# Two-layer graph network, edges gathered by index: stretches of 2048 edges in place of windows with gathered tails

## The diff under test

The windows become stretches. Stretch t+1 starts 2048 edges behind stretch t, or at its tile's first edge if that comes sooner, so a tile may run over the end of its stretch by up to 128 edges, and these are the first chunk of the next stretch. The one-hot group of a tile has, as its 17th, the next stretch's first chunk compared with this tile's nodes. TensorE visits that chunk twice: at the start of the next period for the old tile (`revisit`, with a fixed high and low buffer), then for its own. Only the last tile can still gather a tail, once per layer, so the load of a register and the branch on it leave all other tiles. The sums of a tile end one visit later, and the dense steps that read them move by one place. Of the last tile's own products two are placed inside its own period. The last two periods are taken out of the loop. At the start, the second stretch's place is counted from the first 2048 destinations, ahead of the search that finds the others; a minimum over running stretches replaces the scan that counted the tails landed; and the first keys and one-hots are made ahead of the flag's branch. The edge lists are padded by 2048.

```diff
+SPAN = MAIN * 128
+VIS = MAIN + 1
+OUTSIDE = 1 << 20
...
-C_OWNT, C_OWNC, C_OWN = 13, 1, ((0, 2, 5, 6), (2, 3, 5, 6))
-C_CNT, C_RCP, C_AGG, C_AGGT, C_AGGC, C_MEAN = 2, 2, 4, 4, 7, (8, 10, 11, 12)
+C_OWNT, C_OWNC, C_OWN = 13, 1, (2, 3, 6, 8)
+LAST_OWNT, LAST_OWNC, LAST_OWN = 11, 13, (14, 14)
+TAIL_AT, TAIL_VISIT = 9, 13
+C_CNT, C_RCP, C_AGG, C_AGGT, C_AGGC, C_MEAN = 3, 3, 5, 5, 8, (10, 11, 12, 13)
...
-    with eng.Fori(1, NT // 2) as i:
+    with eng.Fori(1, NT // 2 - 1) as i:
         period(2 * i, 0, i, i - 1, True, True, True)
         period(2 * i + 1, 1, i, i, True, True, True)
+    period(NT - 2, 0, NT // 2 - 1, NT // 2 - 2, True, True, True)
+    period(NT - 1, 1, NT // 2 - 1, NT // 2 - 1, True, True, True)
...
             def window(t, k, at):
                 for column, edges in ((wsrc, src), (wdst, dst)):
-                    sp.dma_start(column[:, bass.ds(t * CH, MAIN)],
-                                 edges[bass.ds(at, MAIN * 128)].rearrange("(p c) -> p c", c=MAIN)).then_inc(s_win[k], 16)
-                    sp.dma_start(column[:, bass.ds(t * CH + TAIL, 1)],
-                                 edges[bass.ds(at + MAIN * 128, 128)].rearrange("(p c) -> p c", c=1)).then_inc(s_win[k], 16)
+                    sp.dma_start(column[:, bass.ds(t * MAIN, 1)],
+                                 edges[bass.ds(at, 128)].rearrange("(p c) -> p c", c=1)).then_inc(s_win[k], 16)
+                    sp.dma_start(column[:, bass.ds(t * MAIN + 1, MAIN - 1)],
+                                 edges[bass.ds(at + 128, SPAN - 128)].rearrange("(p c) -> p c", c=MAIN - 1)).then_inc(s_win[k], 16)
             window(0, 0, 0)
...
             def load_window(t, k, j):
                 hold(sp, s_win[k], 64 * j, s_tick)
-                window(t, k, sp.value_load(starti[0:1, bass.ds(t, 1)], min_val=0, max_val=E - CAP))
+                window(t, k, sp.value_load(starti[0:1, bass.ds(t, 1)], min_val=0, max_val=E))
+            sp.wait_ge(s_second, 1)
+            load_window(1, 1, 0)
             sp.wait_ge(s_starti, 1)
...
                 gather(0, 0, c)
             hold(pool, s_rowi, 1, s_tick)
-            pool.indirect_dma_start(drow[:, :], None, dst.rearrange("(p e) -> p e", p=125),
+            pool.indirect_dma_start(drow[:, :], None, dst[0:E].rearrange("(p e) -> p e", p=125),
                                     bass.IndirectOffsetOnAxis(ap=rowi[:, 0:1], axis=0)).then_inc(s_drow, 16)
-            for c in range(EARLY, MAIN - 1):
+            for c in range(EARLY, MAIN):
                 gather(0, 0, c)
             hold(pool, s_flag, 1, s_tick)
             flag = pool.value_load(flagi[0:1, 0:1], min_val=0, max_val=1)
+            hold(pool, s_tails, 1, s_tick)
+            tail = pool.value_load(tails[0:1, 0:1], min_val=0, max_val=1)
             for L in range(2):
                 with pool.If(flag):
                     if L == 1:
...
-                    if n == 0:
-                        pool.wait_ge(s_landed, 1)
-                    tail = pool.value_load(tails[0:1, t:t + 1], min_val=0, max_val=1)
-                    for c in range(0 if n else MAIN - 1, MAIN):
-                        if c == MAIN - 1:
-                            wait(pool, s_used, n * MAIN)
+                    for c in range(0 if n else MAIN, MAIN):
+                        if t == NT - 1 and c == TAIL_AT:
+                            pool.wait_ge(s_win[0], 64 * (NT // 2 + 1))
                             with pool.If(tail):
                                 gather(L, t, TAIL)
                         if c in SPLIT:
                             wait(pool, s_low, (n - 1) * NS + SPLIT.index(c) + 1)
                         else:
-                            wait(pool, s_used, (n - 1) * MAIN + c + 1)
+                            wait(pool, s_used, (n - 1) * VIS + c + 1)
                         gather(L, t, c)
                 for q in range(LAG):
...
-                    first, last = c == 0, c == MAIN - 1
-                    if last:
-                        pe.wait_ge(s_landed, 1)
-                        tail = pe.value_load(tails[0:1, bass.ds(t, 1)], min_val=0, max_val=1)
+                    if is_last(t) and c == TAIL_VISIT:
...
+                    first, last = c == 0, is_last(t) and c == MAIN - 1
+                    if c == MAIN - 1:
...
+                def revisit(t, k):
+                    n = t + L * T
+                    pe.wait_ge(s_low, (n + 1) * NS + 1)
+                    if L == 0:
+                        pe.matmul(psC[0:PN, k, 0:2], hot[:, TAIL, 0:PN], ones2[:, :], start=False, stop=True)
+                    pe.matmul(psA[0:PN, k, :], hot[:, TAIL, 0:PN], high[:, 0, :], start=False, stop=False)
+                    pe.matmul(psA[0:PN, k, :], hot[:, TAIL, 0:PN], low[:, 0, :], start=False,
+                              stop=True).then_inc(s_used, 1)
...
+                def own(t, k, j, q):
+                    n = t + L * T
+                    if q == 0:
+                        pe.wait_ge(s_w[L], 16)
+                        wait(pe, s_z, n - 1)
+                        if L == 0:
+                            pe.wait_ge(s_xc[k], 16 * (j + 1))
+                        else:
+                            pe.wait_ge(s_fold, 2 * KC)
+                            pe.wait_ge(s_xT, t + 1)
+                    product(n, k, xT, 0, q)
...
-                    if c == C_OWNT and L == 1:
+                    if is_last(t):
+                        for q, place in enumerate(LAST_OWN):
+                            if c == place:
+                                own(t, k, j, q)
...
-                    if c in C_OWN[L]:
-                        if c == C_OWN[L][0]:
-                            pe.wait_ge(s_w[L], 16)
-                            wait(pe, s_z, n - 1)
-                            if L == 0:
-                                pe.wait_ge(s_xc[k], 16 * (j + 1))
-                            else:
-                                pe.wait_ge(s_fold, 2 * KC)
-                                pe.wait_ge(s_xT, t + 1)
-                        product(n, k, xT, 0, C_OWN[L].index(c))
+                    places = C_OWN
+                    if is_last(t):
+                        places = (0, C_AGGT + 1)
+                    for q, place in enumerate(places, KC - len(places)):
+                        if c == place:
+                            own(t, k, j, q)
...
                 def period(t, k, j, jp, chunks, dense, norms):
+                    if chunks and dense:
+                        revisit(t - 1, 1 - k)
...
+            link(v.memset(unit[:, :], 1.0))
+            link(v.memset(slack[:, :, :], OUTSIDE))
+            v.wait_ge(s_win[0], 64)
+            link(v.tensor_copy(firstf[:, :], wdst[:, 0:MAIN]))
+            link(v.tensor_scalar(firstb[:, :], firstf[:, :], float(PN), None, ALU.is_lt))
+            v.tensor_reduce(firstc[:, :], firstb[:, :], AX_X, ALU.add).then_inc(s_firstc, 1)
+            v.wait_ge(s_pfirst, 1)
+            v.tensor_copy(starti[:, 1:2], psH[0:1, 0, 0:1]).then_inc(s_second, 1)
...
+            link(v.tensor_tensor(slack[:, 0, 64:], psA[0:1, 0, 0:NT + 1], cst[0:1, C_STEP:C_STEP + NT + 1], ALU.subtract))
+            span, b = 1, 0
+            while span <= NT:
+                a, b = b, 1 if span == 1 else 3 - b
+                link(v.tensor_tensor(slack[:, b, 64:], slack[:, a, 64:], slack[:, a, 64 - span:64 - span + NT + 1], ALU.min))
+                span *= 2
+            v.tensor_tensor(starti[:, 2:NT + 1], slack[:, b, 66:], cst[0:1, C_STEP + 2:C_STEP + NT + 1], ALU.add).then_inc(s_starti, 1)
+            link(v.tensor_tensor(lag[:, :], slack[:, 0, 64:], slack[:, b, 64:], ALU.subtract))
+            v.tensor_scalar(tails[:, :], lag[:, NT:NT + 1], 0.5, None, ALU.is_gt).then_inc(s_tails, 1)
+            link(v.tensor_reduce(longest[:, :], lag[:, :], AX_X, ALU.max))
             v.wait_ge(s_pfalls, 1)
             link(v.tensor_scalar(flags[:, 0:1], psX[0:1, 0, 0:1], 0.5, None, ALU.is_gt))
-            link(v.tensor_scalar(flags[:, 1:2], longest[:, :], CAP + 0.5, None, ALU.is_gt))
...
-            for L in range(2):
-                link(v.tensor_scalar(tailf[:, 0, L * NT:(L + 1) * NT], tails[:, :], 16.0, None, ALU.mult))
-            span, b = 1, 0
-            while span < 2 * NT:
-                link(v.tensor_copy(tailf[:, 1 - b, 0:span], tailf[:, b, 0:span]))
-                link(v.tensor_tensor(tailf[:, 1 - b, span:], tailf[:, b, span:], tailf[:, b, 0:2 * NT - span], ALU.add))
-                span, b = 2 * span, 1 - b
-            v.tensor_copy(landed[:, :], tailf[:, b, :]).then_inc(s_landed, 1)
+            def keys(L, t, k, j):
+                n = t + L * (T + 1)
+                if L == 0:
+                    v.wait_ge(s_win[k], 64 * (j + 1))
+                    v.wait_ge(s_win[1 - k], 64 * (j + 1 + k))
...
+                n = t + L * T
+                first, end = g * GROUP, CH if g == GROUPS - 1 else (g + 1) * GROUP
```

(125 more changed lines are left out.)

12 lines of the change are left out of this document (5 added, 7 removed).

## The computation

```python
def layer0(x):                       # both layers share src, dst
    agg = segment_sum(x[src], dst, 6250) / maximum(count, 1)[:, None]
    h = x @ w_self.T + agg @ w_neigh.T + bias
    return relu(layernorm(h) * gamma + beta)

def layer1(x):
    h = layernorm(x) * gamma + beta
    mean = segment_sum(h[src], dst, 6250) / maximum(count, 1)[:, None]
    return relu(mean @ W_l.T + b_l + h @ W_r.T) + x

x = layernorm(x + layer0(x))
x = layernorm(x + layer1(x))
```

## The kernel as it stood

| what | before |
|---|---|
| median of 3 runs | 2092.24 us (2091.32 to 2092.89) |
| the profiled execution | 2091.99 us, span 2090.2 us |
| TensorE busy | 1878.2 us (90%) |
| GpSimd busy | 1536.6 us (74%) |
| VectorE busy | 1404.1 us (67%) |
| ScalarE busy | 1146.2 us (55%) |
| gathers of rows | 808 in layer 0, 808 in layer 1 |
| mean granted TensorE clock | 0.975 |

### Its profile

One profiled execution on the slowest core, in us unless ns is written; L12 is line 12 of the kernel. 1 busy time (PEld: TensorE's weight loads), 2 busy tenths in 40 slices (PEclk: granted clock), 3 DMA queues, 4 the chain that ended last, 5 costly groups with the idle time before them and its releaser, 6 DMA issues.

```text
span 2090.2 us, 31653 instructions
## 1 busy us (share of the span) xinstructions
PE 1878.2 (90%) x6264; PEld 1055.2 (50%) x6265; DVE 1404.1 (67%) x2948; ACT 1146.2 (55%) x2110; POOL 1536.6 (74%) x1632
## 2 busy tenths in 40 slices
PE   4999999999999999999968988889889898998988
PEld 3555555555555555555534544445444444444444
DVE  5777677777777677776646666666666666666665
ACT  2555555555555555555545555555555555555554
POOL 6777777777777777777567777777777777777774
PEclk9999999999999999999989999999999999999999
DMA  8888888888888888888667787787777778777784
GB/s 260 267 244 251 245 247 250 243 256 244 249 254 240 253 242 252 248 248 251 185 180 230 231 238 232 237 238 229 240 234 233 240 230 239 231 238 236 232 239 145
DMA packets 217522, 495.38 MB, mean 237 GB/s; under 512 B 88366, under 2 KB 88366, under 8 KB 217107
## 3 DMA queue, kind: packets, MB, share of 16 engines
q0 software_dynamic: 129360, 424.14, 68.2%
q1 hardware_dynamic: 88130, 70.95, 11.6%
HBM read 469.34 MB, written 25.60 MB: 237 GB/s over the span
## 4 chain that ended last, share of the span: by engine, by line
PE 36%; DMA 16%; DVE 15%; ACT 11%; POOL 10%; issue 10%; SPq 0%; DVEq 0%; POOLq 0%; ACTq 0%
PE psH L484 13%; DVE low L744 12%; POOL rows L358 10%; ACT high L558 10%; DMA rows<-x,wsrc 8%; PE psA L479 8%; DMA rows<-z,wsrc 8%; PE psA L475 7%; PE psA L476 5%; DVE hot L731 2%; PE psX L518 1%; DVE psH L797 1%; PE psA L461 1%; PE psC L464 0%; DMA cst<-consts 0%
## 5 line engine op out<-in xcount | busy, mean ns | idle before, releaser
L744 DVE TENSOR_TENSOR low<-rows,high 128x512 fp32r<-128x512 f32 x1200 | 829.9, 692 | 629.3 <-ACT high L558 628.2
L558 ACT ACTIVATE high<-rows 128x512 fp32r<-128x512 f32 x1200 | 756.2, 631 | 849.8 <-DMA rows<-z,wsrc 418.1
L358 POOL DMA_INDIRECT rows<-z,wsrc x808 | 764.6, 946 | 274.0 <-issue 132.3
L358 POOL DMA_INDIRECT rows<-x,wsrc x808 | 769.8, 953 | 254.8 <-DVE low L744 113.8
L475 PE MATMUL psA<-high,hot 128*125 128x512 f32 x1200 | 658.9, 549 | 105.6 <-DVE low L744 100.1
L476 PE MATMUL psA<-low,hot 128*125 128x512 f32 x1200 | 485.0, 404 | 0.0
L475 PEld LDWEIGHTS psA<-high,hot 128*125 128x125 f32 x1200 | 228.9, 191 | 422.5 <-issue 227.2
L479 PE MATMUL psA<-rows,hot 128*125 128x512 f32 x800 | 440.1, 633 | 0.0
L484 PE MATMUL psH<-w,xT 128*125 128x512 f32 x800 | 415.8, 602 | 0.0
L484 PE MATMUL psH<-w,aT 128*125 128x512 f32 x800 | 408.0, 592 | 0.0
L464 PE MATMUL psC<-ones,hot 128*125 128x2 f32 x800 | 361.2, 451 | 50.7 <-issue 34.5
(11 more groups left out here) (87 smaller groups left out, 728.8 us busy)
## 6 DMA issues: line engine op xcount, KB each, us to landing
rows<-x,wsrc POOLq DMA_INDIRECT x808, 3.7
rows<-z,wsrc POOLq DMA_INDIRECT x808, 3.7
xT<-xcol SPq DMA_DIRECT2D x50, 250.0 KB
xs<-x SPq DMA_DIRECT2D x50, 224.0 KB
z<-zo SPq DMA_DIRECT2D x50, 224.0 KB
xs<-z SPq DMA_DIRECT2D x50, 224.0 KB
out<-zo SPq DMA_DIRECT2D x50, 224.0 KB
w<-wT SPq DMA_DIRECT2D x2, 2048.0 KB, 9.6
```

The lines of the kernel that those rows point to most:

```text
L358: pool.indirect_dma_start(rows[:, c, :], None, table[L], bass.IndirectOffsetOnAxis(ap=wsrc[:, column:column + 1], axis=0), engine_sem=s_de ...
L558: act.activation(high[:, i % PARTS, :], rows[:, c, :], ACT.Copy).then_inc(s_high, 1)
L744: v.tensor_tensor(low[:, i % PARTS, :], rows[:, c, :], high[:, i % PARTS, :].bitcast(F32), ALU.subtract).then_inc(s_low, 1)
```

## A guess before measuring

The prediction took GpSimd's gathers to bound the middle of each layer. From 2092.2 us it took 20 for tails, 4 for the start and 3.5 for the ends, and added 0.5 of backlog: 2065 us, between 2056 and 2077.

## Measured

New time over old: 0.9878, so faster.

| what | before | after |
|---|---|---|
| median of 4 runs | 2092.56 us (2091.32 to 2093.26) | 2067.21 us (2066.12 to 2072.32) |
| the profiled execution, span | 2091.99 us, 2090.2 us | 2066.12 us, 2064.3 us |
| gathers of rows | 808 + 808 | 800 + 800 |
| TensorE busy | 1878.2 us | 1951.4 us |
| mean granted TensorE clock | 0.975 | 0.994 |

The ratio is 0.9878 with a 95% interval of 0.9866 to 0.9891: 25.4 us less. The forecast was 2065 us, between 2056 and 2077. The profiled execution of after is the fastest of its four.

The account below looks back on a forecast made before the run.

Parts of the forecast that it names:

- The bound: Middle of each layer: GpSimd sets the pace, one gather per 1.25 to 1.26 us, 0.95 busy and 0.30 fixed gap.
- The tails, 20 us: Both layers: 16 tail gathers leave GpSimd, the last tile's included, at 1.25 us each, 20 us less.
- The second visits cost nothing: TensorE's 49 revisits per layer fit its idle time: free in the steady stretch, 0.5 us backlog at the layer's ends.
- The strongest way to the other side: TensorE becomes the bound in both layers: 98 revisits add 59 us, less 27 gained, about 2124 us; slower had 0.07.
- 0.3 us net: TensorE, per tile: a 0.6 us split visit in layer 0, against the register load and branch that go.
- the register load and branch that leave a tile: TensorE, per tile: their gap of 0.29 us goes, set against the 0.6 us of a split visit.
- The start, 4 us: GpSimd's start waits, 2.91 us for the second window and 2.31 us for TensorE's first visits: 4 of 5.2 us saved.
- The ends, 3.5 us less 0.5: Layer ends: two own products, 1.88 us, move ahead of the last tile's sums, twice: 3.5 us saved, 0.5 backlog allowed.

## Looking back

### Why the prediction was right, and which of its steps was not

The forecast was 2065 us (2056 to 2077), and the kernel took 2067.2 us. The main cause of the gain is the 16 tail gathers that left GpSimd, the engine that sets the pace of both layers with one gather per 1.25 us. With 8 gathers that nobody reads put back in each layer the kernel took 2087.9 us, 20 us more than after by the ratios to before; with the tails alone taken from the kernel before it took 2072.0 us, 21.6 us less than before.

- **The bound.** The prediction read it from a count: 719 gathers in 900 us, each 0.95 us of work and a gap of 0.30. That held. The chain that ended last did not say it, before or after, nor did the busy shares (GpSimd 74%, TensorE 90%):

```profile
PE 36%; DMA 16%; DVE 15%; ACT 11%; POOL 10%; issue 10%; SPq 0%; DVEq 0%; POOLq 0%; ACTq 0%
```

```profile
DMA 23%; DVE 23%; ACT 15%; PE 15%; issue 13%; POOL 9%; DVEq 0%; SPq 0%; POOLq 0%; ACTq 0%
```

  The first line is before's and the second after's. The chain runs through the ring of row buffers, and so through every engine; GpSimd's share is 9 to 10% in both, though its gathers set the pace. That the transfers behind the gathers are the bound was not tried by a run; the DMA engines' share swings between 0.74 and 0.93 in neighbouring stretches of 10 us, while GpSimd is busy 7.57 us in each.

- **The tails, 20 us.** Right: 8 tiles in each layer, the last one among them only because its window was pushed back; after gathers none. With the tails alone gone layer 0's gathers ended 9.5 us sooner and layer 1's took 10.0 us less.

- **The second visits cost nothing.** Right. Without them the kernel took 2068.3 us, with each made twice 2069.2 us, against 2067.2. The strongest way to the other side, TensorE becoming the bound at about 2124 us, did not come near. The step was safer than the prediction could show: it compared 0.3 us net with 1.1 us of idle time per tile, and a further 0.6 us per tile went into the 0.29 us that was left, since busy TensorE holds slack too. One of its terms was mis-sized: it set the register load and branch that leave a tile at 0.29 us. In the same 900 us TensorE waited 27 times ahead of a count product (L464), 1.3 us each, each time at a tile's last chunk, where the load and branch stand.

```profile
PE psC L464 <- issue: 34.5, 27, 1.5
```

  With the tails never taken, and load and branch kept, these waits were 39.1 us in 29 times, and GpSimd kept its pace.

- **The start, 4 us.** Near in size; its reading of the cause was half wrong. It took 4 us of two waits of GpSimd, 2.91 us for the second window and 2.31 us for TensorE. The first is so named by the profile, but it stands ahead of tile 0's last gather, and by the code that gather waits for nothing of the second window. It waits for VectorE's scan of the tails, and a register load follows. The first keys of VectorE stood behind the same scan and another register load, as the prediction said. The first two lines are before's, the third is after's:

```profile
26.53 0.20 DVE L679 CAST landed<-tailf 1x100 int32<-1x100 f32 x1
28.19 0.18 DVE L721 TENSOR_TENSOR key<-wdst,base 128x17 f32<-128x17 int32 x1 [1.46 <-DMA wdst<-dst]
24.42 0.18 DVE L739 TENSOR_TENSOR key<-wdst,base 128x17 f32<-128x17 int32 x1
```

  The keys came 3.8 us sooner and the first visit of TensorE 2.8 us (29.84 to 27.07), and the wait for TensorE fell from 2.31 to 1.66. This is read from code and traces; no run tried it alone. The new kernel's first keys need the second stretch as well: with it read late again the first gather of tile 1 came 3.9 us later behind the gather of destinations.

  The size depends on the execution. The profiled one of after ended layer 0's gathers 15.0 us sooner than before: 10 for eight tails, and of the other 5 it had 3.7 at the 101st gather. Four variants of the new kernel, with the same code ahead of the first tile, came to their 101st gather 3.1 to 6.9 us later than after, so the profiled start of after was a lucky one. By the ratios to before, 0.9895 with the tails alone gone and 0.9878 for the whole change, the start and the ends together are worth 3.6 us, and the two intervals overlap.

- **The ends, 3.5 us less 0.5: this step failed.** It read that two own products hold TensorE 1.88 us, in each layer, and took that off the end when they move ahead of the sums (twice 1.88 is 3.8; the sum used 3.5). But TensorE works off a backlog there: GpSimd ends its last gather at 1012.2 us and TensorE visits chunks until 1022.5 us without a pause. A product put among these visits pushes them back by its own length. What counts is the time from the end of GpSimd's last gather to TensorE's first product of the last tile's sums. In layer 0 it was 13.0 us before, 13.2 after, and 12.6 with the two products put back behind the visits, a kernel that took 2067.9 us; in layer 1 it was 12.8, 12.4 and 12.2. The lines of layer 0 are before's, after's, and that of before with the tails alone gone, whose last gathers end at 1027.19, 1012.19 and 1017.65:

```profile
1040.18 3.60 PE L484 MATMUL psH<-w,aT 128*125 128x512 f32 x8
1025.34 3.68 PE L510 MATMUL psH<-w,aT 128*125 128x512 f32 x8
1029.65 3.60 PE L484 MATMUL psH<-w,aT 128*125 128x512 f32 x8
```

  The last of these is 12.0 us, and 11.6 in layer 1: the last tile's tail visit was worth about 1 us at each end, and the new kernel gave most of it back. The place of the products is 0.5 and 0.2 us of that, the rest stays open; without any second visit it is 13.1 us in layer 0, so it is not these. The 0.9 us that the way between the layers did lose lies behind the products: from ScalarE's last output of layer 0 to layer 1's first gather it took 4.2 us before, 4.6 with the tails alone gone and 3.1 after. By the code GpSimd loads the tail's register ahead of that gather in the first two and not in the third; no run tried that alone.

Added up by what the profiled executions show: 20 us for tails, 5 for the start of layer 0, about 1 at the ends, is 26 us, as their spans differ; by the medians it is 25.4, and the prediction had 27. That the sum came so near is in part luck: it had about 2 us too much at the ends and, by the profiled execution, 1 us too little at the start.

### What to carry to other kernels

An engine that is 74% busy may be the bound: divide a stretch by the number of its instructions, and if each start follows the one before at the same fixed distance, with the same short gap whatever the releaser, as GpSimd's gathers did here, it has no slack and each instruction removed is worth that distance. The releaser that a profile names for a wait is to be checked against what the code waits for: here a wait of 2.91 us at the start was named after a transfer that the gather did not need. Work may then be moved to an engine that is 90% busy, if its own count shows slack. Work moved within a backlog of the same engine gained nothing here; only what leaves the backlog can.

### What the runs showed of the hardware that had not been expected

- **The clock fell behind some of the gaps, and the time did not follow the clock.** In before, the granted clock was 0.83 in three stretches of 10 us between 100 and 300 us (140 to 150, 180 to 190 and 220 to 230 us) and 1.00 in the others, also in 100 to 110 us, with a gap of 1.52 us; in after it was 1.00 in all of them. The timeline of TensorE shows what came before one fall, at the last chunk of a tile, where TensorE loads the tail's register and branches:

```profile
141.56 0.40 PE L476 MATMUL psA<-low,hot 128*125 128x512 f32 x1
143.36 0.27 PE L464 MATMUL psC<-ones,hot 128*125 128x2 f32 x1 [1.41 <-issue]
```

  Busy times by stretches of 1 us, of the same place:

```profile
142.00:143.00 1.00, 0.00 (x0) 0.00 (x0) 0.45 (x2) 0.63 (x1) 0.69 (x2) 1.00 0.84 291
143.00:144.00 1.00, 0.63 (x3) 0.48 (x3) 1.00 (x2) 0.00 (x0) 0.69 (x2) 1.00 0.66 168
144.00:145.00 1.00, 1.00 (x4) 0.53 (x3) 0.39 (x3) 0.28 (x1) 0.69 (x2) 0.55 0.96 254
...
146.00:147.00 1.00, 1.00 (x3) 0.35 (x2) 0.71 (x5) 1.00 (x2) 0.76 (x1) 0.50 0.68 213
...
148.00:149.00 1.00, 1.00 (x6) 0.66 (x5) 0.65 (x1) 0.69 (x2) 0.69 (x2) 1.00 0.63 176
```

  TensorE stood still for 1.41 us, was granted its full 2.4 GHz in the microsecond in which it went on (143 to 144) and then 0.55 and 0.50, which is 1.2 GHz, while it was busy without a pause. In the profiled executions the kernel before without tails, which kept register load and branch, had a mean clock of 0.971; all variants of after, also the one without second visits, had 0.993 to 0.995. The two kernels' layer 1 gathers took the same time, 1000.4 us (clock 0.971) and 1000.8 us (0.994): GpSimd's pace hid the clock altogether. The Trainium skill's page TensorE: Matmul & The Clock Gate, in "Part 1: The HAM clock gate", says that the throttled state is the default and activity releases it; the trace agrees in that the fall comes behind idle time, and the clock is back at 1.00 at 148 us, after busy ones.

- **The start varies, by when a list lands.** VectorE starts its search when the list of all destinations has landed. Its row numbers came at 12.15 us in before and 12.03 in before without tails; in after they came at 12.79, and in five variants of the new kernel at 12.93, 13.43, 15.96, 15.99 and 17.14 us. Waits of VectorE for transfers in the first 40 us, in the last of these, which reads the second stretch late:

```profile
DVE psI L695 <- DMA cst<-consts: 7.0, 1, 7.0
DVE key L739 <- DMA wdst<-dst: 3.9, 1, 3.9
DVE w L698 <- DMA dall<-dst: 2.9, 1, 2.9
```

  In after the wait for this list is 0.3 us and in before there is none. The late landing comes without the early read of the second stretch too, as in this run. It may be that the gathers start 0.5 us sooner (4.2 against 4.7 us) and so are ahead of the list in the queues, or that the first stretch is read in another layout; neither was tried, and it stays open.
